# Graph-attention kernel on one core: half of the adjacency transfers move from SyncE's queue to ScalarE's

### What is the reference?

```python
# x: 8192 x 128 float32; adj: 8192 x 8192 int32, ones with probability 0.000488; W: 128 x 128; a: 256 x 1
Wh = h @ W
Wh1 = Wh @ a[:OUT_F, :]
Wh2 = Wh @ a[OUT_F:, :]
e = jax.nn.leaky_relu(Wh1 + Wh2.T, ALPHA)
attention = jnp.where(adj > 0, e, jnp.float32(NEG_FILL))
attention = jax.nn.softmax(attention, axis=1)
h_prime = attention @ Wh
x = _layernorm(x + jax.nn.elu(h_prime), axis=-1)
```

### What was edited?

The first four transfers and all even ones stay on SyncE. From transfer 5 on, an odd transfer is issued by ScalarE on its own queue, right after the second sign of the transfer four before it, when that sign has completed. The last transfer (127, in two halves) is an odd one too.

```diff
@@ block.sync
             for m in range(NT * DC):
                 slot = m % RA
+                if m >= RA and m % 2:
+                    continue
                 if m >= RA:
                     sp.wait_ge(s_mask, DS * (m - RA + 1))
-                if m < NT * DC - 1:
-                    sp.dma_start(adj_ring[:, slot].rearrange("p q i -> p (q i)"), adj_t[m]).then_inc(s_adj[slot], 16)
-                else:
-                    sp.dma_start(adj_ring[:, slot, 0:CJ].rearrange("p q i -> p (q i)"), adj_t[m][:, 0:CJ * P]
-                                 ).then_inc(s_adj[slot], 16)
-                    sp.dma_start(adj_ring[:, slot, CJ:DJ].rearrange("p q i -> p (q i)"), adj_t[m][:, CJ * P:DJ * P]
-                                 ).then_inc(s_adj_last, 16)
+                sp.dma_start(adj_ring[:, slot].rearrange("p q i -> p (q i)"), adj_t[m]).then_inc(s_adj[slot], 16)
@@ block.scalar, sign(n)
                                      ACT.Sign, bias=half[:, :]).then_inc(s_mask, 1)
+                nxt = m + RA
+                if n % DS == DS - 1 and nxt % 2 and nxt < NT * DC:
+                    act.wait_ge(s_mask, n + 1)
+                    slot = adj_ring[:, nxt % RA]
+                    if nxt < NT * DC - 1:
+                        act.dma_start(slot.rearrange("p q i -> p (q i)"), adj_t[nxt]).then_inc(s_adj[nxt % RA], 16)
+                    else:
+                        act.dma_start(slot[:, 0:CJ].rearrange("p q i -> p (q i)"), adj_t[nxt][:, 0:CJ * P]
+                                      ).then_inc(s_adj[nxt % RA], 16)
+                        act.dma_start(slot[:, CJ:DJ].rearrange("p q i -> p (q i)"), adj_t[nxt][:, CJ * P:DJ * P]
+                                      ).then_inc(s_adj_last, 16)
```

### Where does the old version spend its time?

One profiled execution on the slowest core, in us unless ns is written; L12 is line 12 of the kernel. 1 busy time (PEld: TensorE's weight loads), 2 busy tenths in 40 slices (PEclk: granted clock), 3 DMA queues, 4 the chain that ended last, 5 costly groups with the idle time before them and its releaser, 6 DMA issues.

```text
span 764.3 us, 16416 instructions
## 1 busy us (share of the span) xinstructions
PE 368.1 (48%) x6364; PEld 320.9 (42%) x6364; DVE 443.6 (58%) x1774; ACT 590.0 (77%) x485; POOL 417.7 (55%) x403
## 2 busy tenths in 40 slices
PE   5941322627254363726446372644637264475435
PEld 4831211627143252715335261533527253374435
DVE  4584317274562827456383745637373574869796
ACT  2894666796878879697877969697887978789854
POOL 1010476728375573727567373746637377775573
PEclk9955555755557575655656565565656556576565
DMA  8999999999999999999999999999999999999951
GB/s 344 427 386 429 421 404 408 406 421 407 411 409 405 420 405 414 406 411 408 407 416 404 413 403 411 406 407 414 400 401 404 407 407 398 407 381 409 416 185 37
DMA packets 34286, 299.56 MB, mean 392 GB/s; under 512 B 9242, under 2 KB 11306, under 8 KB 17056
## 3 DMA queue, kind: packets, MB, share of 16 engines
q1 hardware_dynamic: 21312, 276.97, 88.5%
q0 software_dynamic: 12896, 21.54, 8.0%
HBM read 298.32 MB, written 8.45 MB: 401 GB/s over the span
## 4 chain that ended last, share of the span: by engine, by line
DMA 65%; ACT 19%; issue 7%; DVE 5%; PE 3%; ACTq 0%; DVEq 0%
DMA adj_ring<-adj_t 65%; ACT mask_ring L430 13%; ACT L439 2%; ACT agg L440 2%; ACT expd L439 1%; PE psum L1046 1%; PE psum L1092 1%; ACT x_turn L455 1%; PE psum L1033 1%; DVE pack_tmp L529 0%; DVE pack_sum L532 0%; ACT L447 0%; DVE vals L744 0%; DVE left L592 0%; DVE x_all L795 0%
## 5 line engine op out<-in xcount | busy, mean ns | idle before, releaser
L430 ACT ACTIVATE mask_ring<-adj_ring,half 128x2048 bf16<-128x2048 int32 x256 | 498.3, 1999 | 138.0 <-DMA adj_ring<-adj_t 136.1
L402 POOL DMA_INDIRECT vals<-table,nbr_i x320 | 347.0, 1084 | 266.8 <-DVE nbr_i L644 144.5
L1061 PE MATMUL psum<-pack,mask_ring 128*128 128x8 bf16 x4096 | 146.4, 168 | 358.9 <-ACT mask_ring L430 358.9
L1061 PEld LDWEIGHTS psum<-pack,mask_ring 128*128 128x128 bf16 x4096 | 129.3, 103 | 398.4 <-ACT mask_ring L430 391.3
L1092 PE MATMUL psum<-vals,ident 128*128 128x129 f32 x640 | 125.6, 364 | 4.6 <-DVE vals L744 3.6
L1092 PEld LDWEIGHTS psum<-vals,ident 128*128 128x128 f32 x640 | 113.4, 269 | 4.8 <-DVE vals L744 4.8
L590 DVE MAX8 word<-psum 128x8 f32<-128x512 f32 x64 | 44.7, 698 | 117.8 <-PE psum L1061 117.6
L408 POOL DMA_INDIRECT vals<-table,over_i x64 | 65.0, 1016 | 19.5 <-issue 19.5
L765 DVE TENSOR_SCALAR den<-psum 128x4 f32<-128x4 f32 (+2 forms) x20 | 3.1, 156 | 79.8 <-PE psum L1095 79.8
L744 DVE TENSOR_TENSOR vals<-vals,wgt 128x2580 f32<-128x2580 f32 (+2 forms) x20 | 46.3, 2315 | 0.7
L595 DVE MAX8 word<-left 128x8 f32<-128x512 f32 x64 | 44.5, 695 | 2.2
(11 more groups left out here) (130 smaller groups left out, 479.7 us busy)
## 6 DMA issues: line engine op xcount, KB each, us to landing
adj_ring<-adj_t SPq DMA_DIRECT2D x127, 2048.0 KB
vals<-table,nbr_i POOLq DMA_INDIRECT x320
table<-vals POOLq DMA_DIRECT2D x4, 1040.0 KB, 21.5
x_all<-x SPq DMA_DIRECT2D x8, 512.0 KB, 6.5
out<-x_all SPq DMA_DIRECT2D x1, 3328.0 KB
adj_ring<-adj_t SPq DMA_DIRECT2D x2, 1024.0 KB, 17.3
vals<-table,over_i POOLq DMA_INDIRECT x64, 6.8
out<-x_all SPq DMA_DIRECT2D x5, 128.0 KB
```

Of the source, the lines that this page charges most:

```text
L402: nc.gpsimd.indirect_dma_start(out=found[:, k, t, s, :], out_offset=None, in_=table, in_offset=bass.IndirectOffsetOnAxis(ap=nbr_i[:, k, t, ...
L430: nc.scalar.activation(mask_ring[:, n % RM].rearrange("p q i -> p (q i)"), adj_ring[:, m % RA, n % DS * CJ:(n % DS + 1) * CJ].rearrange("p ...
L1061: op = nc.tensor.matmul(psum[:, it % 4, at:at + WJ], mask_ring[:, n % RM, q, :], pack[:, :], start=False, stop=True, skip_group_check=True)
```

### How long did it take before?

| what | value |
|---|---|
| median of three runs | 765.6 us |
| the profiled execution, its time / its span | 766.39 us / 764.3 us |
| ScalarE busy | 590.0 us (77%) |
| VectorE busy | 443.6 us (58%) |
| GpSimd busy | 417.7 us (55%) |
| TensorE matmul busy | 368.1 us (48%) |
| bytes moved by DMA, mean rate | 299.56 MB, 392 GB/s |

### What did the forecast say?

The prediction took the DMA engines, at some 405 GB/s, to bound the adjacency streaming, with ScalarE's 31 us of issues mostly absorbed by idle time. It summed 765.6 + 5 us for a later end to 770.6 us, predicting 770.5 us, range 756 to 788.

### Did it help?

The kernel now needs 9.5% more time.

The changed kernel takes 838.76 us (median of four runs) against 765.52 us for the kernel before (also four runs): the ratio is 1.0947, with a 95% interval of 1.0924 to 1.097. It is 73.2 us slower. The profiled execution took 838.66 us, its span is 836.6 us.

The account below looks back on a forecast made before the run.

Parts of the forecast that it names:

- The direction: Whole kernel: slower than before, at 770.5 us; chance of slower 0.60, within 0.3% 0.17, faster by over 0.3% 0.23.
- the mechanism: Adjacency stream: odd transfers may land before even ones, shrinking lookahead; engines still nearly always fed, only the end about 5 us later.
- its sentence on the other side: Streaming: GpSimd's gathers sharing engines with two streams come late, or ScalarE's exponentials leave both queues empty; 10 to 20 us lost.
- The sum: Whole kernel: 765.6 us before plus 5 us at the end gives 770.6 us, with nothing gained elsewhere.
- The bound by the DMA engines: Second to thirty-eighth slice: engines, not the issuing queue, set the pace at some 405 GB/s; earlier issue brings no data sooner.
- ScalarE's own cost: ScalarE: 62 issues with waits, estimated 0.5 us each, 31 us in all, fitting into 136.1 us of idle time.
- The end of the kernel: Last signs: transfer 126 lands together with 127, so 7.68 us of signs begin one transfer later, about 5 us.
- The rival of fuller engines: Streaming: two queues reach 420 GB/s instead of 405, saving about 20 us, leaving 750 us; faster by over 0.3%: 0.23.

### Why was the prediction wrong?

The prediction was 770.5 us, with a range of 756 to 788; the kernel took 838.76 us. The direction was right, the mechanism and the size were not.

**The main cause.** The gathers of neighbour rows, which GpSimd issues on a third queue, lost turns on the DMA engines. In the trace the busy queues move equal numbers of packets, whatever their size: 407 and 396 in 16 us with one adjacency queue, 214, 221 and 218 with two. An adjacency packet is about 14.6 KB, so each gather packet now waits for two large packets instead of one. GpSimd's issue of a batch (24 gathers) took some 31 us before and takes as long now; at 218 packets instead of 396 I estimate 31 x 396/218 = 56 us of transfer for it (for the first batch, 53.6 us passed from the first issue at 102.65 us to the end of VectorE's wait at 156.26 us), while four tiles of adjacency take about 45 us (some 725 us of streaming by 16 groups of four tiles). The gathers fall behind, and VectorE waits for them for 121.0 us in nine waits (none before); TensorE, then ScalarE's signs, then the adjacency slots wait behind it, and the stream slows down or stands still until the gathers have landed. The writes of the table, on the queue of the gathers, are late too (29.8 us to landing in the median instead of 21.5); with two queues for the first 20 transfers only, which delays the table and the first gathers alone, the kernel took 778.32 us, 12.8 us more than before. The proof is the size of the packets: with both queues kept and each packet halved, the gathers moved 391 packets in 16 us and the kernel took 782.89 us; with the same halving on one queue it took 774.24 us. The second queue then costs 8.7 us instead of 73.2, so 64.6 us of the loss come from the size of the packets.

**The step that failed.** The prediction named the gathers sharing the engines with two streams, but only in its sentence on the other side, and with 10 to 20 us for them together with ScalarE's bursts. Missing was the count of packets: the shares of bytes and of time (8.0% of the engines for the software queue) hid that this queue had nearly every second turn while a batch was issued. The sum took the gathers as off the path, at 0 us, where the packets make 64.6 us, and did not ask how far they could slow down before they came onto it. That was little: in the kernel before, the last gather of the first batch was issued at 114.5 us and needed some 6.9 us to land, and VectorE's step that reads it began at 127.8 us, so I estimate 6 us to spare.

**The bound by the DMA engines**, by which they set the pace and not the queue that issues, was right for the kernel before, and only there. It held as long as ScalarE freed slots in time; after the change the engines moved 180 GB/s in the slice of the first stall, since no slot was free for the next transfer.

**ScalarE's own cost** was put at 31 us of engine time that the idle time absorbs. This held roughly: an issue took 334 ns, an issue with its wait some 0.47 us where a sign followed at once (12.1 us in 26 times), and with the waits and issues kept but only 4 KB moved by each, the kernel took 773.15 us, 7.6 us more than before. Of these, I estimate 5.4 us for the small transfers themselves (0.7% of the engines' time in a span of 770.5 us).

**The end of the kernel** was to cost 5 us, since transfers 126 and 127 would land together. They did not: the last half of 127 came alone, its sign waited 3.64 us for it, and from the last sign to the end there were 30.2 us, against 30.9 us before. This term was nil.

**No gain of bandwidth.** The rival of fuller engines (420 GB/s instead of 405) was put at about 20 us; 15/420 of 700 us are 25 us. It hardly showed: between the stalls two queues moved 409 to 415 GB/s, and with half packets, where the stream kept going, the mean over the span was 384 GB/s, against 388 with one queue. The Trainium skill states in "DMA: Bandwidth & Descriptors", section "Issuing engines are not separate DMA queues", that transfers issued by several engines run on the same 16 DMA engines and that this saves only time of issue; these runs agree.

**What stays open.** The 8.7 us that the second queue costs with half packets is not taken apart: ScalarE's issues (4% of the span in the chain of work that ended last in that run), the order of landing and the last transfers may all have a part in it. That the gathers would hold their pace with full packets on two queues if GpSimd issued fewer of them was not tried.

### What carries over to other kernels?

Before you put a large stream on a second queue, look for small transfers that share its DMA engines and count packets by queue, in the stretch where all of them are busy: a queue with 8% of the engines' time may hold half of the turns, and each further queue of large packets cuts its pace. If the second queue is needed, make the packets of the large streams smaller in proportion, and measure what that costs by itself. Engines that work in order carry such a delay back to the stream that caused it, so a transfer that was never waited for can end up setting the time.

### What was not expected of the hardware?

- Turns go by packets, not by bytes: in 16 us, 214 packets of 14.6 KB on average, 221 of about the same and 218 of 1.7 KB on average (0.37 MB by 218) went through the same engines.
- Halving the run of a partition from 16 KB to 8 KB costs 1.1% on one queue (774.24 us against 765.57 us), a small price beside 64.6 us.
- A late start of the gathers does not last on one queue: with two queues for the first 20 transfers only, the gathers began at 102.8 us instead of 84.4 us, and VectorE waited for gathers once, for 20.8 us, and never again. The kernel took 778.32 us, 12.8 us more than before.
